# Attention row by VectorE and transposes, fp32 products for pair 7 alone, and new orders, loads and banks in a four-layer graph kernel

### What is the reference?

```python
h = relu(layernorm(x)); x = x + L0(h, adj)   # 3-hop graph attention
#   e = leaky_relu(sj + si + ab); t = adj*exp(e) / rowsum
#   relu(h Wk0 + t h Wk1 + t t h Wk2 + biases)
h = relu(layernorm(x)); x = x + L1(h, adj)   # relu([h, (adj h)/deg] W^T)
h = relu(layernorm(x)); x = x + L2(h, adj)   # relu(D (adj + I) D h K + bias)
h = relu(layernorm(x)); x = x + L3(h, adj)
#   s = h w a; A = exp(leaky(8 tanh((s_i + s_j)/8))) * adj
#   (A / rowsum(A) * rowsum(adj)) h w
# x: 128 graphs x 128 nodes x 256 features, adj: 128 x 128 x 128, all fp32
```

### Which lines change?

- The row w a: before, TensorE multiplied the transposed weight with the vector a in fp32. Now VectorE multiplies w with a (a loaded as a row onto all partitions) and sums along each row, which gives a column of 128 values for each half, and TensorE transposes the two columns. The weight copy w_att_t is no longer loaded.
- WHOLE_GCN and WHOLE_ATT hold pair 7 alone; before they held 5, 6 and 7. Pairs 5 and 6 use split products, so VectorE makes four more lo parts.
- Dummies: 10 ahead of the first turn and 3 ahead of score, in place of 16, 2, 4, 2 and 3.
- All step orders (ScalarE and GpSimd too), the order of loads and the banks are new. The weight of the third hop (W2) is the last block and is loaded earlier than the others, ahead of wv. The first products w10 get a semaphore of their own.

```diff
@@ -22,155 +22,155 @@
 SLOPE = 0.2
 SLOPE4 = 0.1
 BLOCKS = 7
-W2, W10, WL1, WGCN, WATT = 0, 1, 3, 5, 6
-DVE_SPLITS = 7
+W10, WL1, WGCN, WATT, W2 = 0, 2, 4, 5, 6
 
 SP_ORDER = {
-    "ldx": [(0, 1), 2, 8, 17, 18, 19, 20, 28],
-    "ldwv": [3],
-    "ldsm": [4],
-    "ldw": [5, 6, 7, 9, 21, 25, 26],
-    "lda": [10, 11, 12, 14, 15, 16, 23, 27],
-    "ldbk": [13],
-    "ldwa": [22],
-    "ldgb": [24],
-    "out": [29, 30, 31, 32, 33, 34, 35],
-    "outf": [36],
+    "ldx": [(0, 1), 3, 7, 10, 12, 13, 16, 17],
+    "ldwv": [5],
+    "ldsm": [2],
+    "ldw": [9, 11, 18, 21, 25, 26, 4],
+    "lda": [8, 14, 15, 19, 22, 23, 24, 28],
+    "ldbk": [6],
+    "ldwa": [20],
+    "ldgb": [27],
+    "out": [29, 30, 31, 32, 33, 34, 36],
+    "outf": [35],
 }
 
 PE_ORDER = {
-    "turn0": [(0, 1), 3, 14, 15, 29, 30, 55, 63],
-    "score": [2],
-    "sconst": [4],
-    "w2": [5, 6, 18, 19, 33, 34, 66, 72],
-    "w10": [7, 11, 24, 25, 41, 50, 83, 88],
-    "s0row": [8, 9, 22, 23, 38, 42, 75, 76],
-    "w10c": [10],
-    "trT": [12, 13, 27, 28, 49, 51, 84, 89],
-    "tin": [16, 17, 31, 32, 52, 53, 90, 91],
-    "tout": [20, 21, 35, 36, 54, 60, 93, 94],
-    "amT": [26, 39, 43, 56, 67, 68, 73, 92],
-    "turn2": [37, 40, 47, 57, 69, 85, 99, 101],
-    "wL1": [44, 45, 58, 59, 79, 97, 104, 105],
-    "agg2": [46, 48, 61, 62, 82, 103, 107, 108],
-    "agg3": [64, 65, 77, 78, 95, 110, 113, (114, 118)],
-    "wgcn": [70, 71, 80, 81, 98, 112, 116, (117, 120)],
-    "late": [74],
-    "s4row": [86, 87, 100, 106, 115, 123, 125, (129, 131)],
-    "agg4": [96, 102, 109, 119, 121, 127, 130, (133, 135)],
-    "watt": [111, 122, 124, 126, 128, 132, 134, (136, 137)],
+    "turn0": [(0, 2), 4, 13, 16, 27, 30, 51, 61],
+    "score": [3],
+    "sconst": [1],
+    "w2": [5, 6, 18, 23, 31, 36, 57, 75],
+    "w10": [8, 10, 24, 28, 40, 53, 82, 89],
+    "s0row": [7, 9, 22, 26, 34, 42, 66, 80],
+    "w10c": [12],
+    "trT": [11, 14, 25, 32, 44, 54, 79, 87],
+    "tin": [15, 17, 29, 35, 47, 59, 83, 90],
+    "tout": [19, 20, 33, 38, 50, 62, 86, 93],
+    "amT": [21, 39, 49, 55, 58, 68, 94, 99],
+    "turn2": [37, 41, 52, 56, 64, 88, 97, 102],
+    "wL1": [43, 45, 60, 67, 72, 95, 104, 105],
+    "agg2": [46, 48, 63, 71, 77, 100, 106, 108],
+    "agg3": [65, 70, 74, 81, 96, 109, 113, (117, 121)],
+    "wgcn": [69, 76, 78, 85, 101, 112, 116, (120, 124)],
+    "late": [73],
+    "s4row": [84, 91, 103, 107, 114, 123, 125, (129, 132)],
+    "agg4": [92, 98, 110, 118, 119, 127, 130, (133, 135)],
+    "watt": [111, 115, 122, 126, 128, 131, 134, (136, 137)],
 }
...
-    "deg": [22, 26, 28, 55, 72, 75, 93, 105],
+    "deg": [20, 33, 39, 52, 60, 95, 109, 127],
-    "x1": [52, 59, 79, 83, 115, 132, 184, 185],
+    "x1": [56, 58, 84, 90, 116, 128, 176, 189],
-    "x2": [98, 100, 127, 129, 168, 203, 220, 222],
+    "x2": [101, 104, 130, 142, 156, 206, 222, 224],
-    "a3lo": [133, 139, 159, 160, 195],
+    "a3lo": [136, 144, 150, 167, 201, 229, 242],
-    "gpre": [146, 148, 165, 171, 199, 235, 245, (246, 255)],
+    "gpre": [139, 153, 158, 175, 208, 238, 246, (256, 263)],
-    "x3": [149, 151, 173, 177, 201, 238, 247, (248, 257)],
+    "x3": [147, 157, 165, 183, 210, 241, 248, (260, 267)],
+    "wacol": [74],
-    "a4lo": [217, 218, 241, 262, 267],
+    "a4lo": [197, 221, 243, 255, 265, 275, 283],
-    "y": [232, 266, 271, 274, 277, 278, 284, (286, 287)],
+    "y": [235, 244, 268, 271, 284, 285, 289, (291, 292)],
...
-WARM_UPS = {('turn0', 0): 16, ('turn0', 1): 2, ('score', 0): 4, ('turn0', 2): 2, ('w2', 0): 3}
+WARM_UPS = {('turn0', 0): 10, ('score', 0): 3}
 WARM_BANK = 7
 
 SCORES_LATER = 0
-WHOLE_GCN = (5, 6, 7)
-WHOLE_ATT = (5, 6, 7)
+WHOLE_GCN = (7,)
+WHOLE_ATT = (7,)
 SUMS_ON_PE = ()
 
 
@@ -209,17 +209,18 @@
         ident = sb("ident", [P, P])
         minus_half = sb("minus_half", [P, G])
         wts = sb("wts", [P, BLOCKS, width])
-        wts_hi = sb("wts_hi", [P, BLOCKS, width], F32R)
-        wts_lo = sb("wts_lo", [P, BLOCKS, width], F32R)
+        wts_hi = sb("wts_hi", [P, W2, width], F32R)
+        wts_lo = sb("wts_lo", [P, W2, width], F32R)
         w2u_hi = sb("w2u_hi", [P, chunks, feat + 2], F32R)
         w2u_lo = sb("w2u_lo", [P, chunks, feat + 2], F32R)
         wv_t_sb = sb("wv_t_sb", [P, chunks, feat])
-        w_att_t_sb = sb("w_att_t_sb", [P, chunks, feat])
-        small_sb = sb("small_sb", [P, 9])
+        a_att_row = sb("a_att_row", [P, feat])
+        small_sb = sb("small_sb", [P, 7])
         aw_sb = small_sb[:, 0:4].rearrange("p (c j) -> p c j", c=chunks)
-        bv_sb, a_att_sb = small_sb[:, 4:6], small_sb[:, 6:8]
+        bv_sb = small_sb[:, 4:6]
         aw_sum = sb("aw_sum", [P, chunks])
 
+        wa_col = sb("wa_col", [P, chunks])
         wa_row = sb("wa_row", [P, feat])
         gcn_bias_row = sb("gcn_bias_row", [P, feat])
         score_const = sb("score_const", [P, 1])
@@ -267,10 +268,9 @@
         agg_hi = sb("agg_hi", [P, 2, RING, chunks, G, P], F32R)
         agg_lo = sb("agg_lo", [P, 2, RING, chunks, G, P], F32R)
 
-        agg_f32 = sb("agg_f32", [P, len(WHOLE_GCN) + len(WHOLE_ATT), chunks, G, P]) if WHOLE_GCN or WHOLE_ATT else None
-
         def whole(s, p):
-            return agg_f32[:, WHOLE_GCN.index(p) if s == 3 else len(WHOLE_GCN) + WHOLE_ATT.index(p)]
+
+            return wts[:, W10 + (s - 3) * RING + p % RING, :].rearrange("p (c b n) -> p c b n", c=chunks, b=G)
 
         def is_whole(s, p):
             return p in (WHOLE_GCN if s == 3 else WHOLE_ATT)
...
@@ -334,6 +334,13 @@
             if count > 0:
                 engine.wait_ge(done[name], count)
 
+        def wait_hw10(engine, p, hi):
+
+            if p == 0:
+                wait(engine, "hw10_first_ps", hi)
+            if p > 0:
+                wait(engine, "hw10_ps", G * (p - 1) + hi)
+
         def halves(n):
             return wts[:, n, :].rearrange("p (c o) -> p c o", c=chunks)
 
@@ -363,7 +370,8 @@
                 sp.dma_start(bias_f32[0:2 * n_bk, :], bk).then_inc(done["bias_in"], 16)
 
             def load_att(*_):
-                sp.dma_start(w_att_t_sb[:, :, :], w_att_t).then_inc(done["att_in"], 16)
+                sp.dma_start(a_att_row[:, :], a_att.rearrange("(a b) -> a b", a=1).to_broadcast([P, feat]))\
+                    .then_inc(done["att_in"], 16)
 
             def load_gcn_bias(*_):
                 sp.dma_start(gcn_bias_row[:, :], b_gcn.rearrange("(a b) -> a b", a=1).to_broadcast([P, feat]))\
...
@@ -513,7 +514,7 @@
             def h0hi(p, lo, hi):
                 act.wait_ge(done["h0t_ps"], G * p + hi)
                 wait(act, "hw2_ps", G * (p - RING) + hi)
-                wait(act, "hw10_ps", G * (p - RING) + hi)
+                wait_hw10(act, p - RING, hi)
                 if p - RING < SCORES_LATER:
                     wait(act, "s0_ps", G * (p - RING) + hi)
                 act.copy(h0t_hi[:, p % RING, :, lo:hi, :], by_chunk("turn0", p, lo, hi)).then_inc(done["h0t_hi"], hi - lo)
@@ -583,6 +584,8 @@
             def agg_hi_copy(s, p, lo, hi):
                 act.wait_ge(done[f"agg{s}_ps"], G * p + hi)
                 if is_whole(s, p):
+                    if is_whole(s, p - RING):
+                        wait(act, f"res{s}_ps", G * (p - RING) + hi)
                     act.copy(whole(s, p)[:, :, lo:hi, :], by_chunk(f"agg{s}", p, lo, hi)).then_inc(done[f"agg{s}_hi"], hi - lo)
                     return
                 wait(act, f"res{s}_ps", G * (p - RING) + hi)
@@ -652,6 +655,16 @@
                 dve.scalar_tensor_tensor(out=bias_l0[:, :], in0=bias_hi[:, :].bitcast(F32), scalar=minus_hi[:, 0:1],
                                          in1=bias_f32[:, :], op0=ALU.mult, op1=ALU.add).then_inc(done["bias_l0"], 1)
 
+            def wacol(*_):
+
+                dve.wait_ge(w_landed[WATT], 16)
+                dve.wait_ge(done["att_in"], 16)
+                dve.wait_ge(done[f"wts_lo{W2}"], chunks)
+                for c in range(chunks):
+                    last = dve.tensor_tensor_reduce(halves(W2)[:, c, :], halves(WATT)[:, c, :], a_att_row[:, :],
+                                                    1.0, 0.0, ALU.mult, ALU.add, wa_col[:, c:c + 1])
+                last.then_inc(done["wa_col"], 1)
+
             def stats_(s, p, lo, hi):
                 if s == 0:
                     dve.wait_ge(x_first_landed if hi < G else x_landed[p], 16)
@@ -681,7 +694,7 @@
             def h0lo(p, lo, hi):
                 dve.wait_ge(done["h0t_hi"], G * p + hi)
                 wait(dve, "hw2_ps", G * (p - RING) + hi)
-                wait(dve, "hw10_ps", G * (p - RING) + hi)
+                wait_hw10(dve, p - RING, hi)
                 if p - RING < SCORES_LATER:
                     wait(dve, "s0_ps", G * (p - RING) + hi)
                 dve.tensor_tensor(h0t_lo[:, p % RING, :, lo:hi, :], by_chunk("turn0", p, lo, hi), h0t_hi[:, p % RING, :, lo:hi, :].bitcast(F32),
@@ -782,7 +795,7 @@
                                              scalar=scale4[:, p, b:b + 1], in1=xs[:, p, b, :], op0=ALU.mult,
```

(113 more changed lines are left out.)

### Where does the old version spend its time?

One profiled execution on the slowest core, in us unless ns is written; L12 is line 12 of the kernel. 1 busy time (PEld: TensorE's weight loads), 2 busy tenths in 40 slices (PEclk: granted clock), 3 DMA queues, 4 the chain that ended last, 5 costly groups with the idle time before them and its releaser, 6 DMA issues.

```text
span 149.9 us, 3245 instructions; the slowest of 8 cores (149.3 to 149.9 us)
## 1 busy us (share of the span) xinstructions
PE 145.2 (97%) x896; PEld 129.3 (86%) x896; DVE 106.3 (71%) x430; ACT 98.0 (65%) x234; POOL 59.3 (40%) x121
## 2 busy tenths in 40 slices
PE   7999999999999999999999999999999999989992
PEld 7999888988988878888999998888888898989891
DVE  1547677486418828390888969978789989999872
ACT  3366697494968474677657856775947677388820
POOL 3220210456317403869051080392722955335120
PEclk9999999999999999999999999999999999999999
DMA  5899976000000000000000000000000002002344
GB/s 94 217 278 286 296 134 206 5 4 0 0 0 2 2 0 4 0 0 2 0 0 4 2 0 4 0 0 0 0 0 2 7 2 70 0 0 77 131 149 140
DMA packets 6253, 7.94 MB, mean 53 GB/s; under 512 B 726, under 2 KB 4188, under 8 KB 6236
## 3 DMA queue, kind: packets, MB, share of 16 engines
q1 hardware_dynamic: 6092, 7.62, 18.0%
q10 hardware_dynamic: 144, 0.13, 0.3%
HBM read 5.65 MB, written 2.10 MB: 52 GB/s over the span
## 4 chain that ended last, share of the span: by engine, by line
PE 93%; DVE 3%; issue 1%; ACT 0%; POOL 0%; DVEq 0%; ACTq 0%; POOLq 0%
PE banks L848 44%; PE banks L866 8%; PE banks L808 6%; PE banks L1014 6%; PE banks L855 5%; PE banks L860 5%; PE banks L996 5%; PE banks L976 5%; PE banks L969 5%; PE banks L930 2%; PE banks L954 1%; DVE xs L710 1%; DVE gcn_sum L744 1%; PE banks L839 1%; PE banks L818 1%
## 5 line engine op out<-in xcount | busy, mean ns | idle before, releaser
L410 POOL TENSOR_TENSOR rstd<-var_eps,minus_half 128x2 f32<-128x2 f32 (+1 forms) x35 | 24.4, 700 | 67.5 <-DVE var_eps L672 67.5
L484 ACT ACTIVATE h_of<-xs,shift,rstd 128x256 f32<-128x256 f32 x48 | 26.4, 597 | 16.7 <-DVE shift L677 16.0
L661 DVE BATCH_NORM_STATS2 stats<-xs 128x6 f32<-128x256 f32 x64 | 23.7, 415 | 6.3 <-DMA xs<-in_x 6.3
L710 DVE SCALAR_TENSOR_TENSOR xs<-banks,xs 128x512 f32<-128x512 f32 x16 | 11.0, 686 | 13.5 <-issue 7.4
L848 PE MATMUL banks<-wts_hi,h2t_hi 128*128 128x512 f32 x32 | 13.0, 406 | 0.0
L848 PE MATMUL banks<-wts_hi,h2t_lo 128*128 128x512 f32 x32 | 12.5, 391 | 0.0
L848 PE MATMUL banks<-wts_lo,h2t_hi 128*128 128x512 f32 x32 | 12.5, 390 | 0.0
L848 PE MATMUL banks<-wts_hi,agg_hi 128*128 128x256 f32 x40 | 11.9, 297 | 0.0
L1014 PE MATMUL banks<-wts,agg_f 128*128 128x256 f32 x48 | 11.4, 381 | 0.2 <-ACT agg_f L586 0.2
L848 PE MATMUL banks<-wts_hi,h0t_hi 128*128 128x512 f32 x28 | 11.5, 411 | 0.0
L848 PE MATMUL banks<-wts_hi,agg_lo 128*128 128x256 f32 x40 | 11.3, 282 | 0.0
(11 more groups left out here) (116 smaller groups left out, 398.1 us busy)
## 6 DMA issues: line engine op xcount, KB each, us to landing
xs<-in_x SPq DMA_DIRECT2D x7, 256.0 KB, 7.7
wts<-in_w SPq DMA_DIRECT2D x7, 256.0 KB, 7.6
out<-xs SPq DMA_DIRECT2D x7, 256.0 KB, 2.3
adj_sb<-in_adj SPq DMA_DIRECT2D x8, 128.0 KB, 6.9
xs<-in_x SPq DMA_DIRECT2D x2, 128.0 KB, 2.5
wv_t_sb<-in_wv_t SPq DMA_DIRECT2D x1, 256.0 KB, 5.3
w_att_t_sb<-in_w_att_t SPq DMA_DIRECT2D x1, 256.0 KB, 9.3
gcn_bias_row<-in_b_gcn SPq DMA_DIRECT2D x1, 128.0 KB, 9.5
```

The costliest lines, as they stand in the source:

```text
L410: pool.tensor_tensor(rstd[:, s, p, lo:hi], var_eps[:, s, p, lo:hi], minus_half[:, 0:hi - lo], ALU.pow)\
L484: last = act.activation(h_of[s][:, p % RING, b, :], xs[:, p, b, :], ACT.Relu, bias=shift[:, s, p, b:b + 1], scale=scale[:, p, b:b + 1])
L661: last = dve.bn_stats(stats[:, max(s - 1, 0), p, b, :], xs[:, p, b, :])
L710: dve.scalar_tensor_tensor(out=xs[:, p, lo:hi, :], in0=change, scalar=0.0, in1=xs[:, p, lo:hi, :], op0=ALU.max, op1=ALU.add).then_inc(done ...
```

### How long did it take before?

| | before |
|---|---|
| time, median of 3 (lowest to highest) | 152.21 us (151.51 to 152.35) |
| span of the profiled execution, slowest core | 149.9 us (cores 149.3 to 149.9) |
| TensorE (PE) busy | 145.2 us, 97% |
| VectorE (DVE) busy | 106.3 us, 71% |
| ScalarE (ACT) busy | 98.0 us, 65% |
| GpSimd (POOL) busy | 59.3 us, 40% |
| granted TensorE clock | 1.000 (core 0: 0.997) |
| DMA | 7.94 MB, over 90% busy in most of 4 to 20 us, then near nothing until the stores |
| agg_lo (L734), 10 subtractions 128x512 on VectorE | 6.7 us, 684 ns each |
| score product with sum (L754), 16 of 128x256 on VectorE | 6.2 us, 421 ns each |
| the attention row on TensorE (L839), 4 passes | 0.87 us in the chain |

### What did the forecast say?

TensorE was taken to bound the kernel: 1.3 us (split), 0.4 us (attention row) and 1.1 us (start) make 2.8 us, less 1.0 us of new waits, so 1.8 us saved and 150.4 us, range 148.7 to 152.9.

### Faster or slower?

Slower: a run takes 1.2% more time than it did.

| | before | after |
|---|---|---|
| time, median | 151.86 us (151.42 to 152.35) | 154.19 us (153.49 to 154.45) |
| ratio to before, 95% interval | | 1.0121 (1.0075 to 1.0167) |
| span by core, profiled execution | 149.3 to 149.9 us | 147.5 to 152.7 us |
| mean granted TensorE clock by core | 0.997 to 1.000 | 0.966 to 0.997 |
| TensorE busy, slowest core | 145.2 us, 97% | 144.0 us, 94% |

What follows compares the result with a forecast made beforehand.

Steps and rivals of the forecast that it cites:

- the term for the start: Before the first weight product: half the dummies go, about 1.3 us can be won, taken as 1.1 us.
- the way to the other side: After 20 passes and a gap, TensorE stays slow through some 6 us, losing 2 to 3 us; 153.0 us, chance 0.18.
- later loads: At the start: their cost is taken off the 1.3 us to be won, leaving 1.1 us.
- less work on TensorE: Pairs 5 and 6 and the attention row: 1.3 us and 0.4 us, 1.7 us less.
- new waits: Near the end, where VectorE is nearly full and new orders can move other work forward: 1.0 us lost.
- The attention row: 0.87 us in the chain becomes two transposes of constant columns; 0.4 us taken as saved.
- the split: Pairs 5 and 6, two layers: eight fp32 passes become twelve split products, four times 0.32, or 1.3 us saved.

### Why was the prediction wrong?

**Main cause.** The dummies were more than filler: they kept TensorE busy until real work came. With 13 in place of 27, most cores ran at half the TensorE rate for part of the time between 8 and 19 us. The kernel before, with only its dummies cut to 13, took 154.32 us, a ratio of 1.0121, and seven of its eight cores showed such a stretch; the changed kernel with six dummies put back took 151.13 us, a ratio of 0.9951. On the slowest core of the changed kernel TensorE was busy for 2.22 of the 4 us from 4 to 8 us, and its clock was 0.50 from 8 to 18 us. The Trainium skill, page "TensorE: Matmul & The Clock Gate", section "What's actually happening", says that the throttled state is the default and that activity releases it, at a rate that is either half or full. The windows of this case's traces agree: on that core five windows in a row, from 8 to 18 us, read 0.50, and the ones at either end, in which the clock changes, 0.97.

**The step that failed** is the term for the start. The prediction took the removed dummies as time won (1.1 us), and in its sum the slow rate stood at nothing: it was named only as the way to the other side, with a loss of 2 to 3 us, 153.0 us and a chance of 0.18. It happened, on six of eight cores, and the time is that of the slowest core. Two things differ from what was said. On the slowest core the rate did not stay slow: it rose (the first turn took 0.41 us, at 5.90 us) and fell back (the second took 0.69 us, at 8.80 us). And the loss was larger: this core lost 5.1 us against an undisturbed one (152.7 against 147.6 us). About 1.6 us of that is the second turn, which came late because of a load; some 3.5 us are left for the slow rate, 1.2 us ahead of the first weight product and 2.3 us behind it. The time of 154.19 us lies above the range, which ended at 152.9 us. A row that should have weighed more was there: the first 32 dummy passes of the kernel before took 6.68 us and lasted until its first turn, at 7.56 us, while 20 passes were going to end near 5.2 us.

**The load order and the step orders made it worse.** The prediction allowed 0.2 us for later loads and took the new orders as neutral at the start. VectorE's shift of graph 1 came behind statistics that wait for the second load of x, 2.12 us on the slowest core. With the two steps exchanged the kernel took 152.79 us, a ratio of 1.0042 in place of 1.0121. So roughly 1.4 us are this wait's part. It made the falls longer and not more frequent: after the exchange 4 to 8 cores still read below 0.99 in every execution, but none below 0.977, where the changed kernel had 0.966.

**The other terms were nearly right in sum, by errors that cancel, which is luck.** On core 5, which kept its clock, the span went from 149.7 us to 147.6 us, 2.1 us less, where 1.8 us was forecast. The forecast was 1.1 us at the start, 1.7 us less work on TensorE and 1.0 us of new waits; measured were 2.3, 1.3 and 1.1 us, and 0.3 us lost behind the last product. These are the last steps in the chain of waits of core 5, before and then after, up to VectorE's last addition:

```profile
145.08 1.74 PE banks L1014 x8
146.83 0.03 issue
```

```profile
142.72 1.74 PE banks L1026 x8
144.46 0.03 issue
```

- Start: the first weight product of this core moved from 12.43 to 10.17 us, 2.3 us and not 1.1 us. The removed dummies are the smaller part of it: on a core that kept its clock in the kernel before with 13 dummies, this product moved by 0.6 us (12.13 to 11.52 us), and with the full change to 10.07 us. So the new orders and loads gave more at the start than the dummies did. From there to the end of the last product it is 134.4 us before (146.83 - 12.43) and 134.3 us after (144.46 - 10.17). So nearly all of the gain was won at the start, and the lighter work on TensorE was given back.
- The attention row: the two transposes took about 0.2 us of TensorE (78.84 us to the next piece at 79.05 us), so some 0.65 of its 0.87 us were saved, more than the 0.4 us assumed.
- New waits: 1.0 us was forecast, and TensorE's idle time from the first weight product to the end of the last product grew by 1.1 us (0.7 to 1.9 us). In windows of core 5 (before, then after; columns PE, PEld, DVE, ACT, POOL, PEclk, DMA share, GB/s) TensorE idles 0.77 us more from 100 to 140 us, and VectorE is at 96%:

```profile
100.00:140.00 40.00, 39.34 (x259) 35.04 (x258) 35.26 (x142) 28.13 (x64) 19.41 (x36) 1.00 0.06 21
```

```profile
100.00:140.00 40.00, 38.57 (x266) 34.69 (x266) 38.48 (x151) 29.64 (x70) 19.79 (x38) 1.00 0.08 28
```

- Another 0.4 us of idle lies between 60 and 100 us (39.57 us busy after, 40.00 before). TensorE's busy time from the first weight product on fell by 1.3 us (133.7 to 132.4 us), where 1.7 us was forecast, 1.3 us for the split and 0.4 us for the row. The added idle time takes nearly all of that back.
- The split of pairs 5 and 6 is still worth having: with 16 dummies and the new orders, making those pairs whole again cost 0.9 us between executions in which no core's clock fell (151.91 against 151.02 us). In the same comparison the kernel before takes 151.62 us (11 of 25 executions), so the changed kernel with 16 dummies is 0.6 us faster than it. That the gain is not larger is then a matter of what the new orders lose elsewhere. Which order loses it was not separated.

**Why 16 dummies did not bring the 147.6 us of the undisturbed core everywhere.** With them put back the spans were 147.7 to 149.3 us. On the core with 149.3 us the passes last until about 7.5 us, so the first turn comes at 7.31 us in place of 5.60 us, the second at 8.76 in place of 7.22 us and the first weight product at 11.86 in place of 10.17 us. ScalarE's new order copies the first turn before it makes graph 1 ready, so the second turn follows the first; and on this core the second load of x was late as well, and would have held the second turn just as long. On the core with 147.7 us the same 32 passes ended at 6.36 us, the load was early, and the first weight product came at 10.12 us. The parts were read from the traces and the table of ScalarE, and not tested by moving that step back.

### What carries over to other kernels?

Before dummies are cut, look at what TensorE does between the last of them and dense work, on every core and at the latest landing of the loads, not only on the slowest core of the old kernel. If that stretch has gaps, price the loss at the whole length in which real work would run at half the rate, and put it into the sum and not only beside it, since one core of eight is enough to set the time. In an ordered queue, don't put a step that waits for a load ahead of one that TensorE needs next.

### What did the runs show of the hardware?

- No single wait has to be long. On the slowest core of the changed kernel the longest wait of TensorE between 4 and 9 us was 1.84 us, the next 0.74 us, and the clock fell to 0.50; in the profiled execution of the kernel before, TensorE was busy all the time from 4 to 10 us on all eight cores and the clock read 1.00 there.
- The kernel before is not free of such falls either. In 14 of its 25 later executions one to four cores read 0.978 to 0.989, and these took 152.24 to 154.84 us; the other 11 took 151.33 to 151.83 us. Where in the kernel these falls lie is open, as no trace shows one.
- Cores of the same execution part here: clocks of 0.966 and 0.997, with spans of 152.7 and 147.6 us. In the profiled execution of the changed kernel the four cores whose second load of x was late (statistics of pair 1 at 6.76 to 7.30 us) read 0.966 to 0.977, and the four where it was early (5.33 to 5.62 us) 0.989 to 0.997. Loads alone don't decide it: of the latter, two fell for a time and two did not.
- The granted clock in the profile can read 1.00 while passes run at half the rate. In the changed kernel with VectorE's two steps exchanged, six dummy passes took 1.49 us on one core, where another took 0.83 us, at a reading of 1.00 on both, and its span was 2.5 us longer (150.2 against 147.7 us). The first dummies have this too: with ten dummies the 20 passes took 3.88 to 4.64 us, some 0.2 us each. The spacing of like passes is the surer reading at the start of a kernel.
- Dummies that began to run faster earlier were not safer: on two cores of the changed kernel the twenty passes took 4.11 and 4.03 us and the clock then fell to 0.966 on average, on two others they took 4.64 us and it held. In that execution the cores with the shorter passes are the ones with the late load, so it doesn't say which of the two counts. The moment at which the rate changes differs from core to core, and no run here shows what sets it.
